# Order of work in the selective-scan passes: join behind the first scan, residual product ahead of the gated ones, Silu behind the ninth decay

**Trace summary.** The page is one execution under the profiler, slowest core; times in us unless marked ns, Lnnn a source line. Parts: engine busy times, 40 slices in busy tenths (PEclk is TensorE's granted clock), DMA queues, the critical chain, the costliest instruction groups (busy, mean ns, idle before and its releaser), DMA issues. The chain is left out here.

```text
span 600.2 us, 6710 instructions; the slowest of 8 cores (590.5 to 600.2 us)
## 1 busy us (share of the span) xinstructions
PE 367.3 (61%) x1568; PEld 213.5 (36%) x1568; DVE 468.2 (78%) x1171; ACT 301.4 (50%) x679; POOL 275.9 (46%) x166
## 2 busy tenths in 40 slices
PE   7299894895946287786978787786867220000323
PEld 3155562573434154434454454444332120000111
DVE  4489994595660969899798979899897679998565
ACT  1389793341246486786859496876852320000022
POOL 3401800800420597869799797969794200001000
PEclk8689896896987598899979697899988755555555
DMA  4696000000001707080621617080710000000000
GB/s 111 165 288 141 4 2 2 0 1 1 1 1 21 261 3 280 1 248 35 194 89 35 248 10 272 3 280 1 227 56 1 1 11 1 9 9 5 0 1 9
DMA packets 24588, 45.41 MB, mean 76 GB/s; under 512 B 8039, under 2 KB 14308, under 8 KB 24420
## 3 DMA queue, kind: packets, MB, share of 16 engines
q1 hardware_dynamic: 22724, 43.84, 23.4%
q10 hardware_dynamic: 1824, 1.14, 1.0%
HBM read 42.49 MB, written 0.39 MB: 71 GB/s over the span
## 5 line engine op out<-in xcount | busy, mean ns | idle before, releaser
L1643 POOL TENSOR_TENSOR m_read<-m_state,m_c_rep 128x1024 f32<-128x1024 f32 x62 | 145.2, 2355 | 10.6 <-DVE bank L1624 3.8
L1528 PE MATMUL bank<-m_read,ident 128*128 128x512 f32 x256 | 129.6, 657 | 26.5 <-POOL m_read L1643 26.5
L1561 ACT ACTIVATE bank<-bank,w_a 128x256 f32<-128x256 f32 (+1 forms) x256 | 101.6, 454 | 30.4 <-DVE bank L1863 13.9
L1586 POOL TENSOR_TENSOR m_inp<-m_u_kept,m_b_rep 128x1024 f32<-128x1024 f32 x32 | 75.1, 2349 | 52.7 <-ACT m_u_kept L1547 47.9
L1613 DVE TENSOR_TENSOR_SCAN m_state<-bank,m_state,m_inp 128x256 f32<-128x256 f32 x128 | 85.0, 729 | 7.7 <-ACT bank L1561 7.0
L1604 DVE TENSOR_TENSOR_SCAN m_state<-bank,m_inp 128x512 f32<-128x512 f32 x64 | 74.6, 1207 | 16.6 <-ACT bank L1561 16.3
L1528 PEld LDWEIGHTS bank<-m_read,ident 128*128 128x128 f32 x256 | 52.4, 210 | 86.9 <-issue 52.4
L556 ACT ACTIVATE s_prob<-bank,s_least 128x512 f32<-128x512 f32 x64 | 43.6, 687 | 10.7 <-DVE s_least L483 6.1
L2244 PE MATMUL bank<-db_follow,db_below 77*77 77x512 f16 x2 | 1.3, 634 | 72.2 <-DVE db_follow L2187 70.1
L483 DVE TENSOR_REDUCE s_least<-bank 128x1 f32<-128x512 f32 x64 | 41.2, 681 | 3.2 <-PE bank L431 3.2
L1586 DVE TENSOR_TENSOR m_inp<-bank,m_b_rep 128x1024 f32<-128x1024 f32 x32 | 38.3, 1218 | 2.0 <-DMA m_b_rep<-m_rows 0.7
(11 more groups left out here) (439 smaller groups left out, 754.7 us busy)
## 6 DMA issues: line engine op xcount, KB each, us to landing
m_b_rep<-m_rows SPq DMA_DIRECT2D x32, 512.0 KB, 7.1
m_c_rep<-m_rows SPq DMA_DIRECT2D x32, 512.0 KB, 9.3
w_taps<-in_mb_conv SPq DMA_DIRECT2D x1, 2048.0 KB
w_in_w<-in_mb_in SPq DMA_DIRECT2D x1, 1024.0 KB
s_k<-kparts SPq DMA_DIRECT2D x6, 128.0 KB, 2.5
w_out_w<-in_mb_out SPq DMA_DIRECT2D x1, 512.0 KB
s_q<-qparts SPq DMA_DIRECT2D x3, 128.0 KB, 2.4
s_q<-qparts ACTq DMA_DIRECT2D x3, 128.0 KB, 3.9
```

The lines of the kernel that those rows point to most:

```text
L1528: done = pe.matmul(self.chip.bank[:, SUM, :], self.chip.ident[:], m.read[:, q % READS, n % PAIR].rearrange("p c t -> p (c t)"), start=(n = ...
L1561: last = a.activation(self.half(DECAY + at % DECAYS, c)[:, first:], step_of(m, k)[:, c, first:], ACT.Exp, scale=m.w.a[:, k // CHUNKS, c, n ...
L1586: return eng.tensor_tensor(lanes(m.inp[:, q % INPUTS]), u.unsqueeze(1).broadcast_to([P, PAIR, NCH, CH]), over_channels(m.b_rep, p), ALU.mult)
L1643: return eng.tensor_tensor(m.read[:, q % READS], lanes(m.state[:, p]), over_channels(m.c_rep, p), ALU.mult)
```

**Timings so far.**

| | before |
| --- | --- |
| median of 3 runs | 602.13 us (600.98 to 602.5) |
| the profiled execution's own time | 602.04 us |
| its span, slowest core | 600.2 us |
| spans of the 8 cores | 590.5 to 600.2 us |
| VectorE busy | 468.2 us (78%) |
| ScalarE busy | 301.4 us (50%) |
| GpSimd busy | 275.9 us (46%) |
| TensorE busy | 367.3 us (61%) |
| join (L1662) starts in the stage looked at | 335.37 us |
| GpSimd product in the scans, mean of one | 2.355 us |

**Computes.**

```python
for i in range(4):
    residual = hs + residual
    hs = layer_norm(residual, norm_w[i], norm_b[i])
    xz = hs @ in_w.T                      # 128 -> 2 x 256
    x, z = split(xz)
    x = silu(causal_conv4(x) + cb)
    x_dbl = x @ xp_w.T                    # rank 64, B 16, C 16
    dt = softplus(x_dbl[:, :64] @ dtp_w.T + dtp_b)
    # for each token, 256 channels x 16 states:
    #   h = exp(dt * A) * h + (dt * x) * B ;  y = sum_n h * C
    y = (y + Dp * x) * silu(z)
    hs = y @ out_w.T
```

**Change tried.** It changes the lists of steps and the number of input buffers (four to six). VectorE: the join of the end pass stands behind the first scan, no longer the second; the statistics stand three steps behind the join, where they stood four behind it; inputs 3 and 4 are both made by VectorE ahead of scan 6, where it made inputs 3 and 6 (one ahead of scan 2, one ahead of scan 6). GpSimd makes inputs 5 and 6 early and input 7 behind three reads. ScalarE: the copy to the residual stands ahead of decay 4, and the two Silu steps and the table load stand behind decay 8, ahead of decay 9; before, they stood behind decay 10. TensorE: the residual's product through the identity is issued ahead of the wait for the join and in one piece; the direct term moves from ahead of the turn to behind sum 9; sums 2 and 3 move ahead of the rank product.

```diff
--- before.py
+++ after.py
@@ -1072,7 +1072,7 @@
 UNITS = DS
 LANES_RUN = PAIR * NCH
 RUN = LANES_RUN * CH
-INPUTS = 4
+INPUTS = 6
 READS = 6
 
 SUM, TURNS, DECAY, WIDE, NARROW = 0, 1, 3, 6, 7
@@ -1083,7 +1083,7 @@
 VECTOR_LAST = (6, 7)
 
 
-POOL_MADE = (2, 4, 5, 7)
+POOL_MADE = (2, 5, 6, 7)
 VECTOR_MADE = tuple(p for p in range(PAIRS) if p not in POOL_MADE)
 
 
@@ -1092,22 +1092,23 @@
 GROUPS = DS // GROUP
 
 TENSOR_ORDER = (
-    ("last sums", 14), ("last sums", 15), ("project", 0), ("sums", 0), ("sums", 1), ("direct", 0), ("turn", 0),
-    ("conv", 0), ("conv", 1), ("gate", 0), ("rank", 0), ("sums", 2), ("sums", 3), ("dt", 0), ("sums", 4), ("sums", 5),
-    ("sums", 6), ("sums", 7), ("sums", 8), ("sums", 9), ("sums", 10), ("sums", 11), ("sums", 12), ("sums", 13))
+    ("last sums", 14), ("last sums", 15), ("project", 0), ("sums", 0), ("sums", 1), ("turn", 0), ("conv", 0), ("conv", 1),
+    ("gate", 0), ("sums", 2), ("sums", 3), ("rank", 0), ("dt", 0), ("sums", 4), ("sums", 5), ("sums", 6), ("sums", 7),
+    ("sums", 8), ("sums", 9), ("direct", 0), ("sums", 10), ("sums", 11), ("sums", 12), ("sums", 13))
 SCALAR_ORDER = (
-    ("decay", 0), ("decay", 1), ("keep", 0), ("decay", 2), ("decay", 3), ("decay", 4), ("add", 0), ("root", 0),
-    ("decay", 5), ("norm", 0), ("turn", 0), ("decay", 6), ("decay", 7), ("decay", 8), ("decay", 9), ("decay", 10),
-    ("x", 0), ("z", 0), ("tables", 0), ("decay", 11), ("rank", 0), ("decay", 12), ("decay", 13), ("mag", 0),
-    ("decay", 14), ("relu", 0), ("over", 0), ("decay", 15), ("small", 0), ("square", 0), ("under", 0), ("big", 0),
+    ("decay", 0), ("decay", 1), ("keep", 0), ("decay", 2), ("decay", 3), ("add", 0), ("decay", 4),
+    ("root", 0), ("decay", 5), ("norm", 0), ("turn", 0), ("decay", 6), ("decay", 7), ("decay", 8), ("x", 0), ("z", 0),
+    ("tables", 0), ("decay", 9), ("rank", 0), ("decay", 10), ("decay", 11), ("mag", 0), ("decay", 12), ("relu", 0),
+    ("over", 0), ("decay", 13), ("small", 0), ("square", 0), ("decay", 14), ("under", 0), ("decay", 15), ("big", 0),
     ("log", 0))
 VECTOR_ORDER = (
-    ("input", 0), ("scan", 0), ("scan", 1), ("join", 0), ("input", 1), ("input", 3), ("scan", 2), ("stats", 0),
-    ("scan", 3), ("root", 0), ("scan", 4), ("scan", 5), ("input", 6), ("scan", 6), ("scan", 7), ("scan", 8), ("scan", 9), ("scan", 10), ("scan", 11), ("scan", 12), ("scan", 13), ("scan", 14), ("scan", 15),
-    ("soft", 0), ("soft", 1), ("soft", 2), ("soft", 3), ("u", 0))
+    ("input", 0), ("scan", 0), ("join", 0), ("scan", 1), ("input", 1), ("stats", 0), ("scan", 2), ("root", 0),
+    ("scan", 3), ("scan", 4), ("scan", 5), ("input", 3), ("input", 4), ("scan", 6),
+    ("scan", 7), ("scan", 8), ("scan", 9), ("scan", 10), ("scan", 11), ("scan", 12), 
+    ("scan", 13), ("scan", 14), ("scan", 15), ("soft", 0), ("soft", 1), ("soft", 2), ("soft", 3), ("u", 0))
 POOL_ORDER = (
-    ("input", 2), ("read", 0), ("input", 4), ("input", 5), ("read", 1), ("read", 2), ("read", 3), ("read", 4),
-    ("input", 7), ("read", 5), ("read", 6), ("read", 7))
+    ("input", 2), ("read", 0), ("input", 5), ("input", 6), ("read", 1), ("read", 2), ("input", 7), ("read", 3), ("read", 4),
+    ("read", 5), ("read", 6), ("read", 7))
 
 
 class Early:
@@ -1664,16 +1665,17 @@
 
     def project(self, pe, k):
         m, s = self.m, self.s
+        pe.wait_ge(self.f["bc_out"], min(k + 2, PASSES))
+        if k >= 1:
+            pe.wait_ge(s["added"], k)
+        pe.matmul(self.half(NARROW, 1), self.chip.ident[:], self.residual(k).rearrange("p t d -> p (t d)"),
+                  start=True, stop=False)
         pe.wait_ge(s["gated"], k + 1)
-
-        pe.wait_ge(self.f["bc_out"], min(k + 2, PASSES))
         for t in range(CT):
             at = k % CHUNKS * CH + t * P
-            pe.matmul(self.half(NARROW, 1)[:, t * D:(t + 1) * D], self.chip.ident[:], self.residual(k)[:, t, :],
-                      start=True, stop=False)
             for c in range(NCH):
                 last = pe.matmul(self.half(NARROW, 1)[:, t * D:(t + 1) * D], m.xs[:, c, at:at + P],
-                                 m.w.out_w[:, k // CHUNKS, c, :], start=False, stop=(c == NCH - 1))
+                                 m.w.out_w[:, k // CHUNKS, c, :], start=False, stop=(t == CT - 1 and c == NCH - 1))
         last.then_inc(s["projected"], 1)
 
     def residual(self, k):
```

**After the run.** The edit cost 1.4% of the run time.

The changed kernel took 612.25 us (median of 4 runs, 606.15 to 616.69), the kernel before 602.08 us: a ratio of 1.0138 with a 95% interval of 1.007 to 1.0206, slower. A gain of 8.6 us had been forecast. The profiled run took 606.15 us; in the other three the mean granted clock of two cores was only 0.74 to 0.75, and the slower of the two reached spans of 607.7 to 614.9 us, so the median holds some us that the profile does not show. Between the two profiled runs the loss is 4.1 us (606.15 against 602.04).

What follows compares the result with a forecast made beforehand. VectorE was taken as the limit in the scan passes, with gaps left by ScalarE. Seven stages saving 1.0 to 1.5 us each, 7 to 10 us in all, less some friction from GpSimd and a statistics wait, gave 593.5 us, range 587.5 to 600.

Steps and rivals of the forecast that it cites:

- The step that failed: Chain from join to convolution: convolution ends 3 to 4 us earlier, so decay 9 starts some 17.5 us into a stage.
- the direct term, counted as what held the turn back: TensorE ahead of the turn: moved away, it no longer holds back the turn, for which ScalarE waited 2.57 us.
- The residual's product ahead of the wait: TensorE, join to convolution: the product no longer stands in the 2.70 us behind the join.
- The step on the tail: From decay 9 to the end of `u`: about 14.5 us, giving back most of the earlier start.
- The base: Length of one stage before the change, (430.9 - 196.6) / 7 = 33.5 us, for seven stages with scans and a front.
- the forecast lengths of 32.4 and 33 us: Stages after the change, with long and halved scans: said to save 1.0 to 1.5 us each, 7 to 10 in all.
- The slower side that had been named: GpSimd's late second read stalls ScalarE through the rank product: about 0.8 us more a stage, 608 us; slower had chance 0.08.

**Why the prediction was wrong.**

The prediction was 593.5 us, a gain of 8.6; the kernel took 612.25 us and became 1.4% slower (4.1 us between the profiled runs). Times "into a stage" below are counted from the end of the product `u` that closes the stage before it, and the lengths of stages leave out the first one of each core.

- **The main cause, left out: TensorE's clock.** The sum priced sums, turn and convolution as if moving the steps ahead of them left their speed as it was. The first sums wait for GpSimd's first product: before, they started 6.9 us into a stage or later, and after the change at 6.9 or 7.2 us, while the projection now ends at 4.4 to 4.5 us. So TensorE idles 2.5 to 2.6 us behind the projection, with a shorter wait of 1.8 to 2.0 us ahead of it. In every stage behind the first of a core the granted clock falls from 1.00 to 0.50 (2.4 to 1.2 GHz) there or just ahead, and stays low for 6.8 us, over the sums and the turn, or for 10.2 us, over the convolution too: 28 of 56 convolutions took 5.4 to 6.0 us in place of 3.7, against 10 of 56 before. With five products of no use put into the idle stretch, and nothing else altered, the kernel took 592.15 us in place of 612.25, and 55 of 56 convolutions took 3.7 us. The Trainium skill, "TensorE: Matmul & The Clock Gate", section "What's actually happening", says that the throttled state is the default and that activity releases it; the traces agree, with 1.00 falling to 0.50 behind an idle stretch and returning under load.
- **The step that failed: the convolution's end 3 to 4 us earlier, and decay 9 some 17.5 us into a stage.** The convolution ended at 15.8 to 16.0 us in most stages with long scans before; after the change at 15.5 us where it was fast and at 17.2 to 17.8 where it was slow. Decay 9 started at 18.3 us or at 20.0 to 20.6 (with halved scans 18.6, or 20.3 to 20.9). The earlier join and statistics did their work: the layer norm's result, ready at 11.1 and 11.6 us before, was ready at 8.9 and 9.4. But the slow sums held the turn until 10.5 and 10.7 us. And the direct term, counted as what held the turn back, held it only in stages with a low clock: before, in 42 of 48 stages the turn started within 0.25 us of the norm.
- **The residual's product ahead of the wait.** The prediction counted it as a gain, since it takes work out of the chain. It does, and it also takes part in the fall of the clock: with it behind the wait again, and nothing else altered, the clock stayed up until the convolution's end in 23 of 48 stages and mostly fell earlier in the others, 53 of 56 convolutions ran at full speed, and the kernel took 598.55 us, 0.6% faster than the kernel before.
- **Slack.** Before, Silu could not start ahead of decay 10 and the table load, 18.2 us into a stage with long scans and 19.5 into one with halved scans, and a convolution that took 5.4 us was over by then. In the changed kernel it waits for the convolution. With the earlier join and TensorE's new order alone, and Silu left behind decay 10, 30 of 56 convolutions were slow and first to last `u` took 232.6 us against 232.9 before.
- **The step on the tail was right.** From decay 9 to the end of `u` 14.5 us had been counted; the trace shows 353.98 to 368.38, 14.4 us. Before, the corresponding piece, from decay 11, was 11.2 us (354.06 to 365.21). Silu must therefore start about 3.2 us earlier than before only to break even. With the convolution fast it started at 15.5 us in place of 18.2, which made the stage with long scans 32.7 us, longer than the 32.0 of before; that with halved scans was 33.2 against 33.8. With it slow, Silu started at 17.3 to 18.1 us and stages were 34.4 to 35.8 us. With the five products of no use, Silu started at 13.8 us and the stage with long scans was 31.0 us long.
- **The base was mis-sized.** The prediction took 33.5 us, the mean of core 4, as the length of every stage and read its chain in one whose projection ran at the low clock (0.50 from 336 to 339 us). Undisturbed stages of the same trace were 32.0 and 33.8 us (means of all, behind the first: 32.4 with long scans, 34.1 with halved), and the convolution mostly started at 12.1 to 12.8 us, not 14.3. So the 3 to 4 us by which the convolution was to come earlier were 0.4 to 0.8 (11.7 and 12.0 us after) at the clocks that the two kernels had, and 2.1 to 2.3 (10.0 and 10.5 us) only with the five products. Set against those means, the forecast lengths of 32.4 and 33 us save about 3 us in three stages of each kind, an estimate, and not 7 to 10.
- **How much each is worth**, an estimate from the rows: a slow convolution made its stage about 2.1 us longer than a fast one of the same kernel, so 28 of them cost about 7 us a core, more than the 6.2 us that the seven stages lost. Without them the change would have gained about 1 us there. With the clock up it gained 6.6 us there (226.3 against 232.9). That the time with the five products, 592.15 us, lies by the forecast of 593.5 does not bear the sum out: its stages of 31.0 and 32.4 us were shorter than the 32.4 and 33 forecast, and its first stages longer than before (35.8 us against 33.4, means of the cores).
- **The slower side that had been named did not happen.** GpSimd's second read, and with it sums 2 and 3, was to come late and stall the rank product. Sums 2 and 3 ahead of that product cost next to nothing: the copy of the rank started right behind decay 9 (353.98, then 354.71 us).
- **Silu's new place without the earlier join and TensorE's new order** is a loss by itself: 608.01 us with 54 of 56 convolutions fast, stages of mostly 33.2 and 34.3 to 34.6 us.

Left open: why the clock falls where it does. The direct term, which used to keep TensorE busy between the sums and the turn, was not put back alone; it stood in its new place in the kernel that took 598.55 us with 53 of 56 convolutions fast, so its move does not make them slow by itself.

**What to carry to other kernels.**

When a step moves earlier on a busy engine, look at which step now has no slack in front of it, and read the length of that step at both levels of TensorE's clock before counting on it. Where TensorE waits twice in a pipeline stage, the place of the waits decided here which work ran at half speed; a product moved ahead of its wait can carry the slow stretch onto the critical step. And take the base of a sum from several stages and cores, since one stage may hold a slow stretch of its own.

**What the runs showed of the hardware that had not been expected.**

Adding 2.3 us of matmuls of no use to a stage shortened it by 1.7 us (32.7 to 31.0) against stages whose convolution was fast anyway, since sums and turn got faster too (3.78 to 1.98 us for the sums). The mean granted clock of the cores rose from 0.78 to 0.79 after the change to 0.82 to 0.84 with these products.

In the changed kernel the clock fell to 0.50 in or just ahead of a wait of 2.5 us in all 48 stages behind the first, and was low for either 6.8 or 10.2 us; where it fell a little later in the stage it stayed low longer, and only then did the low clock cover the convolution. The Trainium skill, "TensorE: Matmul & The Clock Gate", section "HAM oscillation — how this bites in real kernels", tells of a kernel that starts each burst cold behind a wait; the traces here agree, as each stage's first sums ran at half speed (3.78 us) behind their wait.
